# Dense features, their weights and the last top layer's weights padded with zeros to 128 rows and columns

### Which function is being tuned?

```python
e = stack([tbl_f[ids[:, f]] for f in range(39)], axis=1)     # 1024 x 39 x 16
X0 = Xi = e
for W, b in ((W0, b0), (W1, b1), (W2, b2)):                  # 128 outputs each
    Xi = einsum('hjk,bjd,bkd->bhd', W.reshape(128, 39, -1), X0, Xi) + b[None, :, None]
    res.append(Xi.sum(axis=2))
z = concatenate(res, axis=1)                                 # 1024 x 384
h = concatenate([z, dense_ctx], axis=1)                      # 1024 x 400, dense_ctx is 1024 x 16
h = maximum(h @ W_top1 + b_top1, 0.0)                        # W_top1 400 x 512
h = maximum(h @ W_top2 + b_top2, 0.0)                        # W_top2 512 x 256
y = h @ W_top3                                               # W_top3 256 x 1
```

### Which lines change?

The tiles for the dense features (`dn`, `dnT`), for their weights (`wt1d`) and for the third layer's weights (`wt3`) are made 128 rows and columns wide. VectorE writes zeros into `wt1d`, `wt3` and `dn` at the start, and the loads fill in the real rows or columns; the load of `wt3` waits for the zeros. The products and the copies of the dense features then run on the whole tiles. The third layer's product writes 128 rows, of which row 0 is read as before.

```diff
-        wt1d = sb("wt1d", [ND, TOP1])
+
+        wt1d = sb("wt1d", [P, TOP1])
         wt2 = sb("wt2", [P, TOP1 // P, TOP2])
-        wt3 = sb("wt3", [P, TOP2 // P])
+        wt3 = sb("wt3", [P, TOP2 // P, P])
...
-        dn = sb("dn", [P, ND])
-        dnT = sb("dnT", [ND, P])
+        dn = sb("dn", [P, P])
+        dnT = sb("dnT", [P, P])
...
-                sp.dma_start(dn[:, :], dense_ctx[k * P:(k + 1) * P, :]).then_inc(dense_loaded, 16)
+                sp.dma_start(dn[:, 0:ND], dense_ctx[k * P:(k + 1) * P, :]).then_inc(dense_loaded, 16)
...
-                sp.dma_start(wt3[:, :], W_top3.rearrange("(m p) o -> p (m o)", p=P)).then_inc(small_loaded, 16)
+                sp.wait_ge(zeros_done, 3)
+                sp.dma_start(wt3[:, :, 0], W_top3.rearrange("(m p) o -> p (m o)", p=P)).then_inc(small_loaded, 16)
...
-            sp.dma_start(wt1d[:, :], W_top1[3 * H:3 * H + ND, :]).then_inc(small_loaded, 16)
+            sp.dma_start(wt1d[0:ND, :], W_top1[3 * H:3 * H + ND, :]).then_inc(small_loaded, 16)
...
-                pe.transpose(tl[0:ND, 0:P], dn[:, :], ident[:, :]).then_inc(tl_ready, 1)
+                pe.transpose(tl[:, 0:P], dn[:, :], ident[:, :]).then_inc(tl_ready, 1)
...
-                    ins = pe.matmul(tl[0:1, 0:P], lhsT=wt3[:, t:t + 1], rhs=h2T[:, t, :],
+                    ins = pe.matmul(tl[:, 0:P], lhsT=wt3[:, t, :], rhs=h2T[:, t, :],
...
-                    ins = pe.matmul(gr[0:1, 0:P], lhsT=wt3[:, t:t + 1], rhs=h2T[:, t, :],
+                    ins = pe.matmul(gr[:, 0:P], lhsT=wt3[:, t, :], rhs=h2T[:, t, :],
...
-                    act.activation(dnT[:, :], tl[0:ND, 0:P], ACT.Copy).then_inc(tl_done, 1)
+                    act.activation(dnT[:, :], tl[:, 0:P], ACT.Copy).then_inc(tl_done, 1)
...
-                        act.activation(dnT[:, :], tl[0:ND, 0:P], ACT.Copy).then_inc(tl_done, 1)
+                        act.activation(dnT[:, :], tl[:, 0:P], ACT.Copy).then_inc(tl_done, 1)
...
         def _(dve):
+            for tile in (wt1d[:, :], wt3[:, :, :], dn[:, :]):
+                dve.memset(tile, 0.0).then_inc(zeros_done, 1)
```

More of the change, by code:

```diff
@@ L161, in cin_tower @@
         small_loaded = sem("small_loaded")
+        zeros_done = sem("zeros_done")
         w0_summed = sem("w0_summed")
```

### What does the profiler show before the change?

One profiled execution on the slowest core, in us unless ns is written; L12 is line 12 of the kernel. 1 busy time (PEld: TensorE's weight loads), 2 busy tenths in 40 slices (PEclk: granted clock), 3 DMA queues, 4 the chain that ended last, 5 costly groups with the idle time before them and its releaser, 6 DMA issues.

```text
span 1369.0 us, 21766 instructions
## 1 busy us (share of the span) xinstructions
PE 1312.0 (96%) x5941; PEld 1012.6 (74%) x5941; DVE 1026.3 (75%) x3271; ACT 754.8 (55%) x2590; POOL 1078.2 (79%) x1088
## 2 busy tenths in 40 slices
PE   2499999999999999999999999999999999999998
PEld 2367677877778777787777777787777877777777
DVE  2178788768887688777887688866887768876883
ACT  2156565456655566555654566645665556654672
POOL 7678888887888878888788887888788887754573
PEclk9699999999999999999999999999999999999999
DMA  9431321113111131212212131111312112111000
GB/s 267 86 112 46 60 64 44 55 38 79 52 52 46 26 84 46 67 45 40 71 32 72 48 66 57 53 41 37 79 53 67 38 30 80 36 64 50 1 1 1
DMA packets 119818, 78.26 MB, mean 57 GB/s; under 512 B 83192, under 2 KB 88832, under 8 KB 119440
## 3 DMA queue, kind: packets, MB, share of 16 engines
q1 hardware_dynamic: 109712, 74.30, 19.7%
q0 software_dynamic: 9984, 2.58, 2.1%
HBM read 72.97 MB, written 3.87 MB: 56 GB/s over the span
## 4 chain that ended last, share of the span: by engine, by line
PE 86%; POOL 7%; DVE 3%; issue 2%; ACT 1%; DMA 1%; SPq 0%; POOLq 0%; DVEq 0%; ACTq 0%
PE y L449 19%; PE y L451 19%; PE y L450 19%; PE l L425 13%; PE tl L474 5%; PE gr L460 5%; POOL e_land L337 5%; DVE acc L800 2%; PE gr L416 1%; POOL psum L354 1%; PE tl L495 1%; PE tl L487 1%; PE tl L484 1%; POOL total L363 1%; POOL psum L358 1%
## 5 line engine op out<-in xcount | busy, mean ns | idle before, releaser
L800 DVE SCALAR_TENSOR_TENSOR acc<-y,e_sc,acc 128x128 f32<-128x128 f32 x2688 | 739.1, 343 | 183.4 <-PE y L451 181.3
L657 ACT ACTIVATE prods<-y,e_sc 128x128 f32<-128x128 f32 x2048 | 584.7, 372 | 529.0 <-PE y L451 397.5
L449 PE MATMUL y<-w1hi,x1hi 128*128 128x512 f32 (+1 forms) x1280 | 595.0, 465 | 6.2 <-DVE acc L800 4.1
L451 PE MATMUL y<-w1hi,x1lo 128*128 128x512 f32 (+1 forms) x1280 | 494.8, 387 | 0.0
L450 PE MATMUL y<-w1lo,x1hi 128*128 128x512 f32 (+1 forms) x1280 | 494.6, 386 | 0.0
L354 POOL TENSOR_TENSOR psum<-psum,prods 128x512 f32<-128x512 f32 x256 | 348.8, 1363 | 125.3 <-ACT prods L657 100.9
L337 POOL DMA_INDIRECT e_land<-in_tbl,ids_sb x312 | 306.3, 982 | 88.7 <-issue 63.7
L449 PEld LDWEIGHTS y<-w1hi,x1hi 128*128 128x128 f32 x1280 | 241.0, 188 | 94.6 <-issue 22.0
L450 PEld LDWEIGHTS y<-w1lo,x1hi 128*128 128x128 f32 x1280 | 241.4, 189 | 76.2 <-issue 35.8
L451 PEld LDWEIGHTS y<-w1hi,x1lo 128*128 128x128 f32 x1280 | 240.2, 188 | 48.8
L425 PE MATMUL l<-pairs,w0t 117*128 117x512 f32 x448 | 230.3, 597 | 0.3 <-DVE pairs L764 0.3
(11 more groups left out here) (80 smaller groups left out, 521.3 us busy)
## 6 DMA issues: line engine op xcount, KB each, us to landing
x0s<-x_scratch SPq DMA_DIRECT2D x224, 234.0 KB
x0a<-x_scratch SPq DMA_DIRECT2D x32, 234.0 KB
e_land<-in_tbl,ids_sb POOLq DMA_INDIRECT x312, 2.4
gram<-in_L_rec_W SPq DMA_DIRECT2D x2, 2496.0 KB, 12.4
x_scratch<-e_land SPq DMA_DIRECT2D x32, 104.0 KB, 3.9
w2T<-in_L_rec_W SPq DMA_DIRECT2D x2, 760.5 KB, 7.8
wt<-in_W_top SPq DMA_DIRECT2D x1, 768.0 KB
w2T<-in_L_rec_W SPq DMA_DIRECT2D x2, 370.5 KB, 7.7
```

The source lines that it names most:

```text
L449: pe.matmul(bank[:, 0:w], lhsT=hi, rhs=w1hi[:, cols], start=True, stop=False)
L451: pe.matmul(bank[:, 0:w], lhsT=lo, rhs=w1hi[:, cols], start=False, stop=True).then_inc(ready, 1)
L657: ins = act.activation(prods[:, e, j * H:(j + 1) * H], bank[:, j * H:(j + 1) * H], ACT.Copy, scale=e_sc[:, q % 2, d, k * JB + j:k * JB + j ...
L800: ins = dve.scalar_tensor_tensor(a, yj, x, a, ALU.mult, ALU.add)
```

### What were the times without the change?

| | before |
|---|---|
| time, median of 3 runs | 1369.62 us (1369.18 to 1371.06) |
| the profiled execution's own time | 1370.72 us |
| its span in the profile | 1369.0 us |
| granted TensorE clock, mean over the span | 0.989 |
| PE busy | 1312.0 us (96%), 5941 products recorded |
| DVE busy | 1026.3 us (75%) |
| POOL busy | 1078.2 us (79%) |
| ACT busy | 754.8 us (55%) |
| share of TensorE in the chain that ended last | 86% |

### Did it help?

Run time went down by 0.96%.

| | before | after |
|---|---|---|
| time, median of 5 runs | 1369.37 us (1368.64 to 1371.06) | 1356.92 us (1354.95 to 1357.20) |
| the profiled execution's span | 1369.0 us | 1355.4 us |
| PE busy | 1312.0 us | 1297.4 us |
| DVE busy | 1026.3 us | 1028.9 us |

The ratio is 0.9904, with a 95% interval of 0.989 to 0.9917: 12.45 us, or 0.9%, faster. The forecast was 1358.1 us, between 1355.5 and 1361.5.

The account below looks back on a forecast made before the run. The prediction took TensorE, busy 96% of the span, to bound the kernel. It summed 1369.6 - 9.4 (first top layer) - 1.2 (last layer) - 0.9 (last block) = 1358.1 us, between 1355.5 and 1361.5.

Parts of the forecast that it names:

- TensorE bounds the kernel: Whole kernel: TensorE is busy 96% of the span, so tail products spliced into its stream lie on the path.
- The first top layer gains 7 x 1.34 = 9.4 us: First top layer, seven blocks: 1.34 us surplus from going 128 to 16 rows and back four times goes with padding.
- fifteen steps of 0.23 us: First top layer: fifteen products take 4.79 us, where steps at the full-product spacing would take 3.45 us.
- The third layer's single column: Last layer's one-column product, seven blocks: starts 0.33 us after its predecessor instead of 0.23; 7 x 0.17 = 1.2 us.
- about as much again: Behind the last layer's one-column product: a loss guessed about equal to that of its late start.
- The last block gives 0.9 us: Eighth block: 16-row products delay the last Gram product to 1348.96, its operand finished about 1348.0; only 0.9 us available.
- Three memsets before VectorE's first real work: Kernel start, VectorE: three memsets cost about a microsecond, before its first real work at 15 us.
- The weight loads: Padded narrow products: longer loads hide behind products; in the slower case about 0.1 us more on each of 40 shows.
- Little turns into waits: Other engines: VectorE (75%) and GpSimd (79%) have room, so little of the gain should become waits.
- The rival: First top layer: surplus not from row count stays, fuller weight loads become visible, 1373.6 us; chance of slower 0.03.

### Why was the prediction right?

The forecast was 1358.1 us and the measured time 1356.92 us, 12.45 us under the 1369.37 us of before. The main cause is the one that was forecast: in the first top layer TensorE no longer changes between products of 128 rows and products of 16. Each change cost about 0.19 us, eight of them 1.53 us in a block (5.34 us before, 3.81 after, for the same sixteen products), and seven blocks 10.7 us. Putting the four 16-row products in a row, with no padding at all, left two changes of eight and the layer at 4.20 us, and the kernel took 1361.87 us where the one before took 1370.24.

Point by point:

- *TensorE bounds the kernel, so what a tail product costs is on the path.* Right. TensorE stayed busy for 96% of the span, and its waits before the bank products went from 6.2 to 6.8 us only.
- *The first top layer gains 7 x 1.34 = 9.4 us.* The mechanism, the change between 128 and 16 rows, was right; the size was short by 1.3 us: 7 x 1.53 = 10.7. The sum took fifteen steps of 0.23 us for the padded layer, 3.45 us. They took 3.27 us (291.85 to 295.12): fourteen steps of 0.223 us, and 0.14 us from the last product to the next bank's first.
- *The third layer's single column costs 0.17 us a block, 1.2 us in all.* Short again: 0.28 us a block (1.19 against 0.91 us), 2.0 us. The way in was read right (0.33 us against 0.24 after), the way out was guessed "about as much again" and is 0.19 us. The sum is also off by itself: 0.33 less 0.23 is 0.10, and twice that is 0.20 us a block and 1.4 us in all, not 0.17 and 1.2. With this layer alone padded the stretch was 0.91 us too; the time, 1369.44 us against 1370.24, confirms the sign and not the size. In its profiled execution a wait of 1.14 us for VectorE took part of the gain.
- *The last block gives 0.9 us, since the Gram product's operand isn't ready earlier.* Right: 0.91 us, and a wait of 0.36 us for that operand has appeared. With 16 rows put back in the last block alone the trace shows the 3.22 us of before in place of 2.31.
- *Three memsets before VectorE's first real work cost nothing.* Right. They take 0.48, 0.27 and 0.17 us from 0.99 us on, and its first copy waits for a load until 15.4 us, as before. The weight loads were never a danger of the size that was named (0.1 us more on 40 of them): those of the 16-row products took 183 ns before and 192 after, those of the transposed dense features 88 and 138; only the third layer's grew by 0.1 us (82 to 190 ns). After the change they start ahead of their product and are hidden.
- *Little turns into waits.* Right, though not nothing. In six of the seven blocks about 0.1 us is lost where layer 2 starts. ScalarE's copy of the dense features takes 0.29 us for 128 rows instead of 0.25 for 16, its later copy of a Gram tile ends 0.24 us after the last bank product has started instead of 0.13 (242.46 against 242.22 us, before 241.17 against 241.04), and layer 2's first product starts 0.38 us after that bank product (242.60) instead of 0.28 (241.32). The loss is there in the kernels with 64 rows and with 16 rows in seven blocks, which keep the padded transpose and copy, and is missing where only the third layer was padded. That ScalarE's copy is the link is read from the timeline and wasn't tried.

The parts add up to 10.7 + 2.0 + 0.9 - 0.6 = 13.0 us, against 12.45 measured; two terms that were too small and one small loss that was left out brought the forecast within 1.2 us. That it is so close is in part luck: the errors of the two terms add up to 2.1 us, and the loss and the scatter of the times hide about half of them.

The rival, a surplus that has nothing to do with the row count and stays, is ruled out by two kernels with the padded tiles whose dense products read 64 or 96 of the 128 rows and which differ in nothing else: 1368.39 and 1356.98 us.

The Trainium skill, TensorEngine Tiling (Array Packing), Key Properties, says that "Changing tiling mode (not just tile) drains the TensorE", and under Available Configurations it has row tiles of 64 and of 32 rows beside the full 128. The traces agree: 16 and 64 rows pay at every change (5.34 and 5.36 us for the layer), 96 and 128 rows don't (3.80 and 3.81 us). Here the price is 0.19 us a change; that a drain is what takes it, no row shows.

The two profiled executions differ by 13.6 us, more than the medians do. 0.9 us of this were lost before the first bank product (72.88 and 73.79 us) and 1.6 us gained in the last block, where the granted clock was 0.87 before and 1.00 after. A kernel with 16 rows in the last block also had 1.00 there, and had its fall to half clock at 152.8 us instead, so the row count of the last block alone doesn't decide it.

### What carries over to other kernels?

In a stream of 128-row products look for the few narrow ones, and count the changes of shape, not the products: each change cost 0.19 us here, nearly a whole 128x128 product (0.22 us). Pad the operand with zeros beyond 64 rows (96 were as good as 128; nothing between 64 and 96 was tried), or, where padding is dear, put the narrow products side by side, which gave 8.4 us of the 12.45 here. The sign in a trace is a weight load that starts together with its product instead of 0.1 us ahead of it, where TensorE waited for nothing (behind a wait, as that of 0.36 us for the last Gram product, they start together too). Measure up to the second product behind the narrow one: the first starts late, and so does the one after it (0.32 us instead of 0.22).

### What did the runs show of the hardware that wasn't expected?

- The step lies somewhere between 64 and 96 rows, and it is whole: 64 rows cost as much as 16, and 96 as little as 128.
- One output column out of 128 brings a cost of the same kind (0.28 us for the way in and out, where 16 rows cost 0.38), but the transpose of the dense features with 16 columns cost nothing that shows: from the bank product ahead of it to the second behind it takes 0.58 us with 16 columns and 0.57 with 128. Why these two differ stays open.
- TensorE's clock fell to half (1.2 GHz) for 3.41 us in some profiled executions and not in others, and not always at the same place: near the end in three of the four kernels whose last block had 16 rows, at 152.8 us in the fourth, and nowhere past the start in the four with 64 or more. Near the end TensorE was busy for over 90% of the stretch with the fall and without it. The fall there is worth 1.6 us between the two traces compared here, more than the 0.91 us of the Gram product beside it: a difference of two traces has to be split by stretch, with the granted clock beside it, before a cause is named.
